# Experts of a token taken in order of number, with full tiles first and ranks from shifted sums

## What was changed

A token's two experts are taken in order of their number: the first phase gets the lower one, the second phase the higher one, and the two gates are told apart by the sign of what goes into tanh. Neither phase can then use all eight experts (the last is never the lower, the first never the higher), and a phase has 56 tiles, not 57. In each phase all full tiles come first, expert by expert, and then one short tile of each expert that has a rest, so that the table has 16 segments a phase. It is made in three pieces (the first eight tiles of the first phase, the rest of that phase, the second phase). The region ends are blanked during the first eight tiles of their own phase.

Where a part has more than five tiles, VectorE sums the one-hots over the tiles with four shifted additions, and two matmuls are left of the ranks. The second tap row of the convolution stands ahead of the ranks and the rows matmuls. GpSimd no longer drains into `end1`, and SyncE waits for its own list of semaphores in its place.

```diff
-NT = (T - EF) // TR + EF
+SEGS = 2 * EF
+NT = (T - EF + 1) // TR + EF - 1
+FULL = (T - (EF - 1) * (TR - 1) + TR - 1) // TR
+EARLY = 8
...
-        LN_STEPS, RT_STEPS, GT_STEPS = 15, 16, 19
-        STEPS_CHOOSE = 14
...
+        def tiles_of(i, p):
+            a, b = parts(i)[p]
+            return TG * (b - a)
+
+        def choose_steps(i, p):
+            return 19 if tiles_of(i, p) > TG else 15
+
+        def choice_steps(i, p):
+
+            return sum(choose_steps(j, q) + 5 for j in range(i + 1) for q in range(len(parts(j))) if (j, q) < (i, p))
...
-            def region_ends(f, experts):
-                for e in experts:
-                    first = sp.value_load(padrow[0:1, f, e:e + 1], min_val=0, max_val=EF * REGION - TR)
-                    sp.dma_start(rows[f][bass.ds(first, TR), :].rearrange("(p j) c -> p j c", j=NJ),
-                                 blank[:, :, :]).then_inc(pad_out[f], 16)
+            def region_ends(f, e):
+                first = sp.value_load(padrow[0:1, f, e:e + 1], min_val=0, max_val=EF * REGION - TR)
+                sp.dma_start(rows[f][bass.ds(first, TR), :].rearrange("(p j) c -> p j c", j=NJ), blank[:, :, :]
+                             ).then_inc(pad_out[f], 16)
...
-                if f == 0 and isinstance(t.k, int) and 0 <= t.r < EF:
-                    region_ends(1, (t.r,))
+                if isinstance(t.k, int) and 0 <= local(f, t) < EF:
+                    region_ends(f, local(f, t))
+                if not isinstance(t.k, int) and t.r == SX // 2:
+                    sp.wait_ge(pad_out[f], 16 * EF)
 
             sp.wait_ge(pads_ok, 1)
-            region_ends(0, range(EF // 2))
             for u in range(2):
                 sp.wait_ge(split_out[u], 16 * 2 * EF)
             sp.wait_ge(bias_out, 16)
@@ -444,19 +462,21 @@
             sp.wait_ge(cv2_ok, NP * NC)
             sp.wait_ge(table_ok, 1)
             load_w(0, Tile(0, 0))
-            sp.wait_ge(end1, 4)
+            load_w(0, Tile(0, 1))
+            sp.wait_ge(x1_ok, NP * NG)
+            sp.wait_ge(xr_act, NP * NG)
             firsts = [address(0, Tile(0, k)) for k in range(2)]
             for u in range(2):
                 for g in range(NG):
                     sp.wait_ge(scat[u][g], 16 * TG * (NP // 2))
-            sp.wait_ge(pad_out[0], 16 * EF)
+            assert 2 * SX <= FULL
             for k in range(2):
                 fetch(0, Tile(0, k), firsts[k])
-            load_w(0, Tile(0, 1))
+            sp.wait_ge(table_ok, 2)
             rounds(sp, 0, round_)
+            sp.wait_ge(table_ok, 3)
             load_w(1, Tile(0, NT))
             load_w(1, Tile(0, NT + 1))
-            sp.wait_ge(pad_out[1], 16 * EF)
             firsts = [address(1, Tile(0, NT + k)) for k in range(2)]
             for k in range(SX):
...
-            pool.drain().then_inc(end1, 1)
-
-            pool.wait_ge(end1, 4)
+            pool.wait_ge(end1, 3)
...
-                n = TG * (parts(i)[p][1] - parts(i)[p][0])
-                mm(ranks[:, 0:n + 1, :], before[:, :], cnt[:, 1:n + 2, :], True, False)
-                for d in range(n, 1, -1):
-                    pe.matmul(ranks[:, d:n + 1, :], ones[:, :], cnt[:, 1:n + 2 - d, :], start=False, stop=False,
-                              skip_group_check=True)
-                mm(ranks[:, 0:n + 1, :], ones[:, :], cnt[:, 0:n + 1, :], False, True).then_inc(rank_ok, 1)
+                n, own = tiles_of(i, p), cnt[:, 0, ZERO:, :]
+                mm(ranks[:, 0:n + 1, :], before[:, :], own[:, 1:n + 2, :], True, False)
+                if n > TG:
+                    last = mm(ranks[:, 0:n + 1, :], ones[:, :], cnt[:, 2, ZERO:ZERO + n + 1, :], False, True)
+                else:
+                    for d in range(n, 1, -1):
+                        pe.matmul(ranks[:, d:n + 1, :], ones[:, :], own[:, 1:n + 2 - d, :], start=False, stop=False,
+                                  skip_group_check=True)
+                    last = mm(ranks[:, 0:n + 1, :], ones[:, :], own[:, 0:n + 1, :], False, True)
+                last.then_inc(rank_ok, 1)
...
                 if is_pair(i):
                     conv(i, u, g, 0)
+                    conv(i, u, g, 1)
                 for part in due("rank", i, u, g, 1):
                     rank(*part)
                 if is_pair(i1):
@@ -667,7 +688,6 @@
                     wait(pe, x1_sb, i1 * NG + g1)
                     rows_and_logits(i1, g1)
                 if is_pair(i):
-                    conv(i, u, g, 1)
                     conv(i, u, g, 2)
...
-            pe.wait_ge(end1, 4)
+            pe.wait_ge(end1, 3)
...
-            act.wait_ge(pads_ok, 1)
-            for e in range(EF // 2, EF):
-                first = act.value_load(padrow[0:1, 0, e:e + 1], min_val=0, max_val=EF * REGION - TR)
-                act.dma_start(rows[0][bass.ds(first, TR), :].rearrange("(p j) c -> p j c", j=NJ),
-                              blank[:, :, :]).then_inc(pad_out[0], 16)
...
-                    dve.tensor_tensor(hot, rvb, wide(pos), ALU.is_equal).then_inc(sm, 1)
-                    dve.wait_ge(sm, n.up())
+                    if k == 0 or number is not None:
+                        dve.tensor_tensor(hot, rvb, wide(pos), ALU.is_equal).then_inc(sm, 1)
+                        dve.wait_ge(sm, n.up())
...
-                top2(tmp[0], EF, rev[:, :], tmp, keys, gt_step, count)
-
-                dve.memset(cnt[:, n + 1, :], 0.0)
-                dve.tensor_copy(cnt[:, 1:n + 1, :].rearrange("p t (k e) -> p k t e", k=2), gt[:, 2:4, 0:n, :]
-                                ).then_inc(cnt_ok, 1)
-                step(dve.tensor_tensor(gap[:, 0, 0:n], keys[1], keys[0], ALU.subtract))
+                top2(tmp[0], EF, rev[:, :], tmp, keys, keys[2:4], gt_step, count)
+
+
+                place = order2[:, 0:2, 0:n]
+                dve.tensor_tensor(order2[:, 0, 0:n], keys[2], keys[3], ALU.max)
+                dve.tensor_tensor(order2[:, 1, 0:n], keys[2], keys[3], ALU.min)
+                dve.tensor_tensor(order2[:, 2, 0:n], keys[2], keys[3], ALU.is_gt)
+                step(dve.tensor_tensor(order2[:, 3, 0:n], keys[1], keys[0], ALU.subtract))
+                two = [128, 2, n, EF]
+                step(dve.tensor_tensor(gt[:, 2:4, 0:n, :], rev[:, :].unsqueeze(1).unsqueeze(1).to_broadcast(two),
+                                       place.unsqueeze(3).to_broadcast(two), ALU.is_equal))
+                dve.memset(cnt[:, 0, ZERO + n + 1, :], 0.0)
+                copied = dve.tensor_copy(cnt[:, 0, ZERO + 1:ZERO + n + 1, :].rearrange("p t (k e) -> p k t e", k=2),
+                                         gt[:, 2:4, 0:n, :])
+                if n > TG:
+                    step(copied)
+
+                    for k, d in enumerate((1, 2, 4, 8)):
+                        src, dst = (0, 1, 2, 1)[k], (1, 2, 1, 2)[k]
+                        added = dve.tensor_tensor(cnt[:, dst, ZERO + 1:ZERO + n + 1, :],
+                                                  cnt[:, src, ZERO + 1:ZERO + n + 1, :],
+                                                  cnt[:, src, ZERO + 1 - d:ZERO + n + 1 - d, :], ALU.add)
+                        if d < 8:
+                            step(added)
+                    added.then_inc(cnt_ok, 1)
+                else:
+                    copied.then_inc(cnt_ok, 1)
+                step(dve.scalar_tensor_tensor(gap[:, 0, 0:n], order2[:, 2, 0:n], -0.5, order2[:, 3, 0:n],
+                                              ALU.add, ALU.mult))
                 dve.sem_inc(gap_ok, 1)
-                assert count.n == STEPS_CHOOSE, count.n
+                assert count.n == choose_steps(i, p), count.n
...
-            step(dve.tensor_scalar(tk[:, 0, :, :], rows_of, float(REGION), float(-EF * REGION), ALU.mult, ALU.add))
-            step(dve.tensor_tensor(tk[:, 0, :, :], base[:, :, :], tk[:, 0, :, :], ALU.add))
-            step(dve.tensor_scalar(tki[:, :, :], tk[:, 0, :, :], float(TR - 1), None, ALU.add))
-            step(dve.tensor_scalar(tki[:, :, :], tki[:, :, :], TR.bit_length() - 1, None, ALU.logical_shift_right))
-            step(dve.tensor_copy(tk[:, 1, :, :], tki[:, :, :]))
-
-            src = tk[:, 1, :, :]
-            for k, d in enumerate((1, 2, 4)):
-                dst = tk[:, 4 if k == 1 else 2, :, :]
+            size, jump = tk[:, 0, :, :], tk[:, 3, :, :]
+            step(dve.tensor_tensor(tki[:, 0, :, :], base[:, :, :], first_of[:, :, 0:EF], ALU.subtract))
+            step(dve.tensor_scalar(tki[:, 1, :, :], tki[:, 0, :, :], TR.bit_length() - 1, None,
+                                   ALU.logical_shift_right))
+            step(dve.tensor_copy(size[:, :, 0:EF], tki[:, 1, :, :]))
+            step(dve.scalar_tensor_tensor(first_of[:, :, EF:SEGS], size[:, :, 0:EF], float(TR), first_of[:, :, 0:EF],
+                                          ALU.mult, ALU.add))
+            step(dve.tensor_tensor(size[:, :, EF:SEGS], base[:, :, :], first_of[:, :, EF:SEGS], ALU.is_gt))
```

(98 more changed lines are left out.)

## What the kernel has to compute

```python
x = x + conv_block(layernorm_channels(x))      # 1x1 conv, 4 conv experts (top 2 per image), 1x1 conv, silu
xf = layernorm_tokens(tokens(x))               # 25600 x 128
top_w, top_i = top_k(xf @ Wg + bg, 2)          # 8 experts, 2 for each token
top_w = softmax(top_w)
out = 0
for e in range(8):                             # weights of expert e: 128x512 and 512x128
    h = gelu(xf @ W1[e] + b1[e])
    out = out + w_dense[:, e:e + 1] * (h @ W2[e] + b2[e])
t = tokens(x) + out
```

## Where the time went without the edit

| what | us |
|---|---|
| time, median of 3 runs (lowest to highest) | 1331.3 (1326.73 to 1333.67) |
| the profiled execution's own time | 1330.66 |
| its span | 1328.9 |
| TensorE busy | 1205.7 (91%) |
| VectorE, ScalarE, GpSimd busy | 931.0, 770.8, 777.1 |
| last index of the routing ready, table steps of VectorE | 526.6, 526.75 to 536.8 |
| last scatter of the first stage issued | 533.2 |
| first matmul of the second stage | 547.46 |
| TensorE's wait for the first rows of the second phase | 14.8 |

### Its profile

One profiled execution on the slowest core, in us unless ns is written; L12 is line 12 of the kernel. 1 busy time (PEld: TensorE's weight loads), 2 busy tenths in 40 slices (PEclk: granted clock), 3 DMA queues, 4 the chain that ended last, 5 costly groups with the idle time before them and its releaser, 6 DMA issues. The chain is left out here.

```text
span 1328.9 us, 23458 instructions
## 1 busy us (share of the span) xinstructions
PE 1205.7 (91%) x6470; PEld 926.0 (70%) x6470; DVE 931.0 (70%) x2562; ACT 770.8 (58%) x1388; POOL 777.1 (58%) x874
## 2 busy tenths in 40 slices
PE   5699989999999993499999999997799999999994
PEld 4466666666666652388888888885588888888883
DVE  6567777776764776377777777775477777777773
ACT  2135454554546433377777777774477777777773
POOL 0243646737254276067776667767176766666776
PEclk8799999999999986699999999999799999999997
DMA  5854546433221223868797867583465756646640
GB/s 208 298 164 136 179 145 202 133 105 117 70 93 57 63 101 128 324 229 314 260 311 270 290 204 259 164 286 117 162 222 194 253 204 242 246 154 208 202 169 8
DMA packets 88465, 248.85 MB, mean 187 GB/s; under 512 B 37460, under 2 KB 37732, under 8 KB 79296
## 3 DMA queue, kind: packets, MB, share of 16 engines
q1 hardware_dynamic: 55120, 166.54, 37.8%
q0 software_dynamic: 31680, 79.01, 16.3%
q10 hardware_dynamic: 1584, 2.34, 0.5%
HBM read 216.02 MB, written 89.91 MB: 230 GB/s over the span
## 5 line engine op out<-in xcount | busy, mean ns | idle before, releaser
L910 ACT ACTIVATE h<-psM,wset 128x512 f32<-128x512 f32 x456 | 301.1, 687 | 205.7 <-PE psM L578 205.6
L578 PE MATMUL psM<-xh,wset 128*128 128x512 f32 x912 | 372.2, 409 | 4.0 <-DVE xl L1272 3.9
L1284 DVE TENSOR_TENSOR hl<-h,hh 128x1024 fp32r<-128x1024 f32 x228 | 279.5, 1226 | 117.6 <-ACT hh L916 113.7
L557 POOL DMA_INDIRECT second_rows<-xg x228 | 249.5, 1094 | 107.1 <-issue 71.9
L561 POOL DMA_INDIRECT out<-xg x228 | 245.3, 1076 | 108.3 <-issue 72.9
L532 POOL DMA_INDIRECT first_rows<-xr,idx x200 | 198.0, 990 | 169.1 <-DVEq L1146 111.5
L578 PE MATMUL psM<-yp,wcur 64*128 64x320 f32 x1440 | 221.7, 449 | 9.7 <-DMA wcur<-wexp 9.7
L578 PEld LDWEIGHTS psM<-xh,wset 128*128 128x128 f32 x912 | 173.2, 190 | 41.8 <-DVE xl L1272 5.8
L578 PEld LDWEIGHTS psM<-yp,wcur 64*128 64x128 f32 x1440 | 135.3, 191 | 74.0 <-issue 27.0
L578 PE MATMUL psG<-hh,wset 128*128 128x512 f32 x456 | 184.8, 406 | 1.0 <-DVE hl L1284 1.0
L578 PE MATMUL psT<-hh,wset 128*128 128x512 f32 x456 | 184.8, 406 | 1.0 <-DVE hl L1284 1.0
(11 more groups left out here) (165 smaller groups left out, 1720.7 us busy)
## 6 DMA issues: line engine op xcount, KB each, us to landing
wset<-w_split SPq DMA_DIRECT2D x114, 1026.5 KB
xg<-first_rows SPq DMA_DIRECT2D x57, 520.0 KB, 4.3
xg<-second_rows SPq DMA_DIRECT2D x57, 520.0 KB, 3.8
x0T<-xc SPq DMA_DIRECT2D x40, 320.0 KB, 5.0
xt<-x SPq DMA_DIRECT2D x7, 1600.0 KB, 9.1
second_rows<-blank SPq DMA_DIRECT2D x9, 520.0 KB, 3.2
wcur<-wexp SPq DMA_DIRECT2D x32, 144.0 KB, 3.0
w_raw<-wffn POOLq DMA_DIRECT2D x16, 256.0 KB, 4.2
```

The lines of the kernel that those rows point to most:

```text
L557: pool.indirect_dma_start(rows[1], bass.IndirectOffsetOnAxis(ap=where, axis=0), xg[:, t.x, j, :], None, bounds_check=ROWS - 1, oob_is_err= ...
L578: return pe.matmul(o, l, r, start=start, stop=stop)
L910: act.activation(h[:, c, :], psM[:, c, :], ACT.Gelu, bias=bias(t, c)).then_inc(h_ok, 1)
L1284: dve.tensor_tensor(hl[:, t.two, a:a + 2, :], h[:, a:a + 2, :], hh[:, t.two, a:a + 2, :].bitcast(F32), ALU.subtract).then_inc(hl_ok, 1)
```

## Forecast, written ahead of the run

TensorE was taken to bound the kernel wherever the change acts. From 1331.3 us, 12.9 (tiles), 6 (waits), 10 (ranks) and 5 (turn) came off, giving 1297; 5 us for weights made 1302 us, range 1286 to 1316.

## Measured

The kernel now needs 1.2% less time.

The changed kernel took 1316.05 us (median of 4 runs, 1314.97 to 1317.46), beside 1332.49 us (1326.73 to 1335.45) for the kernel before: a ratio of 0.988, with a 95% interval of 0.985 to 0.992. It is faster by about 16 us; 1302 us had been predicted, with a range whose upper end is 1316.0.

The account below looks back on a forecast made before the run.

Parts of the forecast that it names:

- Two tiles at 6.45 us each, 12.9 us: Expert stage: TensorE is busy all the time at 6.45 us a tile; one tile fewer a phase takes off 12.9 us.
- The turn, 5 us, with VectorE's drain in the place of GpSimd's: Between the stages: TensorE no longer waits for GpSimd's drain; VectorE's drain, ending near 542 us, replaces it; gain 5 us.
- The longer choice costs about 1.5 us a part, but 6 us of TensorE's 23 us of waits are gained: Convolution stage: the earlier second tap row gives VectorE 1.8 us, its choice grows about 1.5 us a part; 6 us gained.
- The shorter ranks free 10 us of a bound TensorE: Convolution stage: fewer rank matmuls save TensorE about 1.0 us on seven large parts, 0.45 on eight of ten tiles; 10 us.
- 5 us for weights: Expert stage: short tiles and small experts fetch 1 MB of weights tile after tile, 361 GB/s for eight tiles; 5 us added.

## Review

### Why the prediction was too low

The change made the kernel 1.2% faster, 1332.49 to 1316.05 us; the direction was right, but 29 us had been forecast, down to 1302 us, and 16 came. Nearly all of the missing time lies in the convolution stage, which gave 1.0 us of 16. The rest of the sum missed by less: 1.3 us at the tiles, 1.2 at the turn and 1.6 behind the last transposes were lost, and 5 us allowed for weights were not needed.

**The main cause.** The steps that the change adds to VectorE's choice of experts (1.86 us for a part of 15 tiles, 1.56 for ten) stand in a loop with TensorE, and they used up what the new order of the convolution gained there. In that stage neither engine alone sets the time but a loop over both: TensorE spreads the normalising factors of a group, VectorE makes the normalised rows, then chooses the experts of a part, then adds the residual, and only then can TensorE go on with its rows matmuls. The change put the second tap row of the convolution beside VectorE's part of the loop, and made that part longer. The first alone is worth more than the whole change: the kernel before with nothing but the new order ended its first stage 20.6 us earlier (505.8 us, not 526.4), took 1310.0 us beside 1328.2 us, and had TensorE busy in 120 of 120 us of the steady stretch. The rest of the change gave back 19.7 us of these 20.6: the first stage of the changed kernel ended at 525.5 us. Of the 19.7, 13.6 us are the net price of making the ranks from four shifted additions instead of matmuls (with the additions out and the rank matmuls back on TensorE the stage ended at 511.9 us, and the kernel took 1302.1 us). The other 6.1 us were not taken apart; the steps that put the experts in order of number and the wider one-hot are among them, since they lengthen the choice by another 0.58 us for 15 tiles. Each of these stretches is from one trace, and not all from the same set of runs, which moves them by about 2 us: by the medians of one set the order is worth 18.1 us (1328.2 to 1310.0), and the additions cost 11.9 us against the kernel of that set that differs from the changed one only in its late fetch (523.8 to 511.9 us). So the new order is worth 18 to 21 us in that stage, and the additions cost 12 to 14.

Point by point:

- *Two tiles at 6.45 us each, 12.9 us.* Right: TensorE was busy throughout at 6.45 us a tile, and the second stage got 11.6 us shorter, 1.3 less than that.
- *The turn, 5 us, with VectorE's drain in the place of GpSimd's.* Nearly right in size, 3.8 us, but incomplete in cause: the time from the last index to the first matmul fell from 21.0 to 17.2 us, it ended with VectorE's drain at 542.7 us, and with the fetch put back behind the meeting of the engines it was 22.2 us. So the early fetch gave the whole gain; leaving out GpSimd's drain alone gave none, as VectorE's wider tables took its place.
- *The longer choice costs about 1.5 us a part, but 6 us of TensorE's 23 us of waits are gained.* This step failed. The gain was the small difference of two terms of nearly the same size, and the cost among them was sized too low: the choice got 1.86 us longer for 15 tiles, 1.56 for ten, and the tap row that covers it takes 1.75 us, so that 3.50 us of cover a pair stand against 3.42 us of longer choice. The waits of a steady pair went from 1.31 + 0.93 = 2.24 us to 1.56 + 0.80 = 2.36 us, and those of the whole kernel from 24.0 to 25.6 us. Nothing was gained. The step had set the cover against a mean wait of 1.2 us, where what counts is the length of each engine's part of the loop.
- *The shorter ranks free 10 us of a bound TensorE.* Too high, and with its price in another term. On TensorE the ranks fell from 1.07 to 0.31 us for 15 tiles and from 0.60 to 0.25 for ten, 7 x 0.76 + 8 x 0.35 = 8.1 us over the stage. These 8 us did show in the time: a steady pair took 55.9 us, 56.9 before. But its price was the additions, 1.28 us of the loop for 15 tiles, more than the 0.76 us that they save TensorE. Cost and gain were booked in different terms of the sum, which hid that the exchange loses.
- *What the sum had no term for.* Only 5.8 us were gained from the first to the last tanh of the image router, 407.8 to 402.0 us, and 3.0 us were lost behind it. There TensorE's wait for the one-hots of a ten-tile part grew from 2.4 to 3.2 us, and the last two choices have no tap rows beside them. One choice of five tiles took 3.70 us there up to its end, 3.24 before. Another 1.8 us were lost in the first 36 us, but that is mostly the single execution: in the kernel with only the late fetch, which is the same up to the turn, the same start took 0.5 us more than before, not 1.8.
- *5 us for weights.* Not needed: TensorE waited for no weights, at 335 GB/s it was busy in 50 of 50 us.

The lengthening of the choice follows what the Trainium skill says under VectorE: DVE Perf Modes, in the section on the TRN2 errata: a VectorE instruction on SBUF pays a fixed cost besides its elements; for a float32 addition of two tensors it gives (N + 151) / 0.96 ns. The trace agrees, for comparisons of two tensors too: the comparisons that make the one-hots took 0.24, 0.32 and 0.41 us for 80, 160 and 240 elements, where estimates from that formula are 0.241, 0.324 and 0.407, and ordering 15 elements took 0.17 us an instruction. Most of a small step is the fixed part.

### What to carry to other kernels

Where an engine that looks bound waits for another at the same place in every round, write the loop down, with the time of each engine in it, before adding a step to either: the ranks' work moved off TensorE into VectorE's part of the loop saved 0.76 us and cost 1.28. The Trainium skill, in Perfetto Trace Analysis under Optimization Strategy, says to find the gaps of the contended engine and what blocks there, and then to start that dependency sooner or finish it faster; here starting independent work ahead of the wait was worth about 20 us by itself. In a bundled change time the pieces one by one: about two thirds of what the order gained in that stage (13.6 of 20.6 us) were eaten by one other piece, the additions.

### What the runs showed of the hardware

Some waits of TensorE cost more than their length, and not each time alike. In the changed kernel, after one of 2.79 us at 171 us the ten rows matmuls took 2.60 us, where they take 1.40 at 2.4 GHz; the mean granted clock from 150 to 215 us was 0.97. With the second tap row put back in its old place, one wait of 3.18 us was followed by rows matmuls of 1.55 us and tap rows of 4.99 us, and the same wait a pair later by 1.40 and 3.50 us. The waits of 1.56 us in the late pairs of the changed kernel were followed by rows matmuls of 1.40 us each time. So a kernel with the longer waits can be slower than its waits say. Three early pairs took 176.3 us in the changed kernel and 168.1 us with the additions out and the rank matmuls back. The waits for the residual in them add up to 12.5 and 4.2 us, 8.2 us less, and the rank matmuls take 3.3 us of that back. The rest of the 8.2 us comes from slower matmuls: those right behind the waits of 3.65 and 2.79 us took 3.2 us more than at 2.4 GHz. In three late pairs, without slow matmuls, the two kernels differ by 3.0 us.

Small matmuls are cheap even with a weight load each: fourteen rank matmuls of 16 to 224 columns took 0.93 us in the trace of before, 66 ns each, while the four additions that replaced them took 1.23 us of VectorE.
